# One state's product with C in four moved from VectorE to GpSimd

### What is the reference?

```python
dt = jax.nn.softplus(dt + dt_proj_b[None, :, None])
A = -jnp.exp(A_log)
def step(state, inp):
    d, b, c, u = inp
    dA = jnp.exp(d[..., None] * A)
    state = state * dA + (d * u)[..., None] * b[:, None, :]
    y = jnp.einsum('bdn,bn->bd', state, c)
    return (state, y)
...
y = y + D[None, :, None] * x
y = y * silu(z)
```

### What does the change do?

For the six steps j = 6, 10, 14, 18, 22 and 26, GpSimd makes the product with C, directly behind its product with B of step j + 2, which it issues at the start of head a = (j + 2) / 2. The product counts on a semaphore of its own, `c_pool`, and the count of `cmul` skips these steps. The scan of step j + 2, which writes the state's slot again, waits for `c_pool`, and so do the DMA that adds to y and the load of the rows of B and C of step j + 4.

```diff
+        c_pool = sem("c_pool")
+
+        def on_pool(j):
+            return j % 4 == 2 and 6 <= j <= 26
+
+        def c_pool_count(j):
+            return (j - 2) // 4
+
+        def cmul_count(j):
+            return j + 1 - sum(on_pool(k) for k in range(j + 1))
...
                     sp.wait_ge(dbu_done, j - 3)
-                    sp.wait_ge(cmul, j - 3)
+                    if on_pool(j - 4):
+                        sp.wait_ge(c_pool, c_pool_count(j - 4))
+                    else:
+                        sp.wait_ge(cmul, cmul_count(j - 4))
...
+            def times_c(j):
+                pool.wait_ge(scanned, j + 3)
+                pool.wait_ge(bc_load[2], 32 * (j // 4 + 1))
+                pool.wait_ge(y_summed, 16 * (j - 1))
+                pool.tensor_tensor(cstate[:, 0, :].rearrange("p (m t) -> p m t", t=CH),
+                                   state[:, 0, :].rearrange("p (m t) -> p m t", t=CH),
+                                   c_all[:, 2, :].unsqueeze(1).to_broadcast([P, DM, CH]), ALU.mult).then_inc(c_pool, 1)
+
             def add_y(s, half, j):
-                pool.wait_ge(cmul, j + 1)
+                if on_pool(j):
+                    pool.wait_ge(c_pool, c_pool_count(j))
+                else:
+                    pool.wait_ge(cmul, cmul_count(j))
...
                 if not first:
                     make_dbu(s, 0, loads, 2 * a)
+                if on_pool(2 * a - 2):
+                    times_c(2 * a - 2)
...
                 scan_parts(2 * a)
+                if on_pool(2 * a - 2):
+                    times_c(2 * a - 2)
                 past_q(p, i)
...
             def scan(s, j):
                 dve.wait_ge(da_done, j + 1)
                 dve.wait_ge(dbu_done, j + 1)
+                if on_pool(j - 2):
+                    dve.wait_ge(c_pool, c_pool_count(j - 2))
...
                             scan(0, j + 2)
                             for t in range(2):
                                 lo_v(t, PRE_UNITS + V_U + t, PRE_HI + PAIR_HI * p + 20 + t)
-                            times_c(2, j + 2, 32 * (p + 1))
```

### What does the profiler show before the change?

One profiled execution on the slowest core, in us unless ns is written; L12 is line 12 of the kernel. 1 busy time (PEld: TensorE's weight loads), 2 busy tenths in 40 slices (PEclk: granted clock), 3 DMA queues, 4 the chain that ended last, 5 costly groups with the idle time before them and its releaser, 6 DMA issues.

```text
span 628.7 us, 10479 instructions
## 1 busy us (share of the span) xinstructions
PE 573.0 (91%) x3588; PEld 503.0 (80%) x3588; DVE 427.7 (68%) x827; ACT 377.7 (60%) x880; POOL 427.9 (68%) x363
## 2 busy tenths in 40 slices
PE   6899898999999989999798765999999999999994
PEld 4658877988989889888698655878888888888884
DVE  3858899999898898998878973853333444433334
ACT  4789889777787777867877743464543332222222
POOL 5807965776888779873544868666887666666652
PEclk9989999999999999999989986999999999999998
DMA  6041373846847476573661576346543444343322
GB/s 239 1 151 60 84 175 81 185 87 145 180 110 172 108 172 162 140 169 79 168 171 37 142 184 154 103 143 163 150 146 99 110 116 116 107 108 106 108 57 67
DMA packets 40681, 79.45 MB, mean 126 GB/s; under 512 B 4564, under 2 KB 13148, under 8 KB 40508
## 3 DMA queue, kind: packets, MB, share of 16 engines
q1 hardware_dynamic: 35136, 60.64, 34.0%
q0 software_dynamic: 4880, 17.30, 14.2%
q10 hardware_dynamic: 620, 0.94, 0.7%
HBM read 59.47 MB, written 2.10 MB: 98 GB/s over the span
## 4 chain that ended last, share of the span: by engine, by line
PE 61%; DVE 16%; ACT 12%; issue 4%; DMA 3%; POOL 2%; SPq 0%; POOLq 0%; ACTq 0%; DVEq 0%
PE ring L1407 15%; PE ring L1408 14%; PE ring L1409 14%; PE acc L1407 5%; PE acc L1409 5%; PE acc L1408 5%; DVE state L1137 4%; ACT prob L789 2%; DMA y<-stage 2%; ACT prob L780 2%; DVE z_lo L1081 2%; ACT prob L787 2%; ACT prob L778 2%; DVE stage L1145 1%; DMA stage<-in_xT 1%
## 5 line engine op out<-in xcount | busy, mean ns | idle before, releaser
L1341 DVE TENSOR_TENSOR over_v_hi<-over_pT_hi,ring 128x512 f32<-128x512 f32 x56 | 38.4, 686 | 121.1 <-PE ring L1409 116.0
L505 POOL TENSOR_TENSOR dbu<-dtu,bc 128x1024 f32<-128x1024 f32 x32 | 81.4, 2546 | 23.4 <-DVE state L1137 22.0
L982 ACT ACTIVATE over_pT_hi<-ring 128x512 f32<-128x512 f32 x56 | 33.5, 599 | 97.0 <-PE ring L1409 95.2
L1407 PE MATMUL ring<-xT_hi,wqk_hi 128*128 128x512 f32 x208 | 84.0, 404 | 2.4 <-issue 1.5
L1408 PE MATMUL ring<-xT_lo,wqk_hi 128*128 128x512 f32 x208 | 82.1, 395 | 0.0
L1409 PE MATMUL ring<-xT_hi,wqk_lo 128*128 128x512 f32 x208 | 81.8, 393 | 0.0
L1137 DVE TENSOR_TENSOR_SCAN state<-da,dbu 128x1024 f32<-128x1024 f32 x32 | 77.0, 2407 | 0.9 <-ACT da L795 0.9
L1349 DVE TENSOR_TENSOR over_v_hi<-over_v_hi,over_v_lo 128x512 f32<-128x512 f32 x56 | 54.6, 979 | 12.8 <-DMA over_v_lo<-w_blocks 6.1
L1407 PE MATMUL ring<-xT_hi,over_u 128*128 128x512 f32 x144 | 58.4, 405 | 5.3 <-DVE over_v_hi L1341 5.1
L665 POOL TENSOR_TENSOR q_lo<-over_v_hi,q_hi 128x512 fp32r<-128x512 f32 x28 | 37.4, 1355 | 36.7 <-ACT q_hi L989 36.7
L513 POOL DMA_DIRECT2D y<-stage x32 | 28.7, 896 | 44.5 <-DVE stage L1145 22.8
(11 more groups left out here) (216 smaller groups left out, 1983.0 us busy)
## 6 DMA issues: line engine op xcount, KB each, us to landing
bc<-bc_dram SPq DMA_DIRECT2D x64, 256.0 KB, 4.4
y<-stage POOLq DMA_DIRECT2D x32, 512.0 KB, 7.0
over_v_lo<-w_blocks SPq DMA_DIRECT2D x16, 512.0 KB
over_v_lo<-w_blocks SPq DMA_DIRECT2D x24, 256.0 KB
wqk_raw<-in_wqk SPq DMA_DIRECT2D x18, 256.0 KB, 4.1
wv_raw<-in_wf SPq DMA_DIRECT2D x14, 256.0 KB, 3.1
wqk_raw<-in_wf SPq DMA_DIRECT2D x14, 256.0 KB, 2.7
dt<-in_wf SPq DMA_DIRECT2D x12, 256.0 KB, 3.2
```

The costliest lines, as they stand in the source:

```text
L505: pool.tensor_tensor(dbu[:, s % 2, :].rearrange("p (m t) -> p m t", t=CH), dtu[:, :, half * CH:(half + 1) * CH], b_all[:, s, :].unsqueeze( ...
L982: act.activation(silu_g[:, s], bank(2 + 2 * c), ACT.Silu).then_inc(silu_d, 1)
L1341: dve.tensor_tensor(hid[:, s], silu_g[:, s], bank(3 + 2 * c), ALU.mult).then_inc(hid_d, 1)
L1407: pe.matmul(dst, lhs[0], rhs[0], start=start and n == 0, stop=False, skip_group_check=True)
```

### What were the times without the change?

| what | before |
|---|---|
| median of 3 runs | 631.54 us (630.58 to 633.2) |
| the profiled execution's own time | 630.58 us |
| its span | 628.7 us |
| TensorE matmul busy | 573.0 us, 91% |
| VectorE busy | 427.7 us, 68% |
| ScalarE busy | 377.7 us, 60% |
| GpSimd busy | 427.9 us, 68% |
| product with C, line 1145, VectorE, x32 | 55.2 us, mean 1724 ns |
| product with B, line 505, GpSimd, x32 | 81.4 us, mean 2546 ns |
| chain that ended last: TensorE, VectorE, ScalarE | 61%, 16%, 12% |

### What happened to the run time?

Change in run time: +0.38%.

The kernel after takes 635.02 us (median of 20 runs, 631.44 to 638.62) against 632.96 us before (20 runs, 629.95 to 634.97). The ratio is 1.0038 with a 95% interval of 1.002 to 1.0056: slower by about 0.4%, which is 2.4 us by the ratio (the two medians are 2.1 us apart). The profiled execution after took 637.48 us, 6.9 us more than the one of before. It lies high in its own range, and that of before (630.58 us) low in its own, so the two traces show the places of the loss but overstate its size.

A forecast was written before the change was run, and what follows sets the result against it. TensorE was taken to set the time, VectorE counting only where TensorE waits for it. 0.8 + 2 x 0.3 = +1.4 us at most, less bank releases, gave +0.8 us: 632.3 us, range 629.5 to 635.0.

The forecast's parts named there:

- VectorE's relief at a pair's end wins TensorE nothing: Six pair ends: one product off VectorE at each (one costs 2.55 us) wins 0 us of TensorE time; VectorE waits for ScalarE.
- The rival: Head start up to 2.55 us per pair shortens later z_lo, q_lo waits, 0.5 us each: about 628.5 us; 0.08 for over 0.5% faster.
- the product with B moves onto VectorE's product with C in heads 4 and 6: Next product with B (135.38) moves to about 137.8, onto VectorE's at 137.68; softmax inverses behind it late, 0.3 us per head.
- heads 8 and 10 have only idle time to lose: No term for these heads: most of the six delays were put into GpSimd's idle time or buffers needed 10 us later.
- Most of the six delays run into GpSimd's idle time: GpSimd's added 2.40 us per product mostly falls into its idle time or buffers needed 10 us later; only two things felt.
- head 4 loses 0.8 us by GpSimd's quad product: Line 493 ends at 129.14 instead of 126.74; VectorE's line 1110 starts at 128.33; 0.8 us passes to k_lo, scan, z_lo.
- a little that earlier bank releases return: Unlocated deduction: earlier bank releases return a little, taking the sum from +1.4 us at most to +0.8 us.

### Why the forecast missed

The main cause: GpSimd's added work makes it later, so that its next product with B holds VectorE's product with C or scan, and what stands behind that holds TensorE, whose clock can then fall to 1.2 GHz. With GpSimd's product with B merely made twice, and VectorE keeping all its products, the kernel took 636.30 us, a ratio of 1.0055 (1.0023 to 1.0088); with the moved product cut to 8 of 512 tokens, so that GpSimd has next to no added work but all the waits of the change, it took 631.25 us, a ratio of 0.998 (0.9955 to 1.0005).

The forecast was 632.3 us, within 629.5 to 635.0, no difference that counts. Its steps, one by one:

- **That VectorE's relief at a pair's end wins TensorE nothing** held. VectorE waits for ScalarE instead: before, once for 0.71 us behind the product at 120.81 us; after, at the same place, for 0.67, 0.61, 0.67 and 0.96 us. The cut product (0.998) and the move in heads 4, 12 and 14 alone (633.05 us, 0.9994) show a gain of 0.2% at most as measured, within their intervals. The rival, relief that shortens the later waits to 628.5 us, or 0.5%, lies just outside the first of them.
- **That the product with B moves onto VectorE's product with C in heads 4 and 6, for 0.3 us each,** is the failing step. In head 4 nothing moved: GpSimd had waited 1.43 us behind its instruction on y, that wait took up the delay, its product with B came 0.05 us later (counted from scan 6), and VectorE's product took 1.22 us. In head 6 the two met, and the term was too small: the product with C went from 1.92 to 3.10 us, ScalarE waited 1.14 us for the softmax inverses behind it, TensorE waited 1.90 us in two pieces where it had waited 0.99, and the next scan got 0.90 us later, three times the term. The forecast had read that place off head 4, where the product had 1.2 us to itself and slack behind it. In head 6 it already took 1.92 us before the change: the slack was spent. Nor did the product with B move by the 2.4 us that were assumed, but by 1.0 us (counted from scan 11). That was worse: an instruction of VectorE is held by one of GpSimd that started ahead of it, and where VectorE started first GpSimd waited (before, its product with B at 236.52 us took 4.39 us, behind a scan begun at 236.14 us). By the forecast's own figures, 137.8 us for the product with B against 137.68 us for VectorE's, it would have been GpSimd that waits.
- **The clock behind such a wait** was missing from the sum. The waits of 0.81 and 1.09 us in head 6 were followed by some 3.5 us of TensorE at 1.2 GHz, which cost 1.7 us, more than the added wait. It is not certain to come: with the product with B made twice the same waits passed at full clock in the profiled execution, and the clock fell only later, at 269 us. What ties the falls to the waits is where they lie. Between 174 and 300 us, the traces of the five kernels with a loss (the full change; the products moved in heads 6 and 8 alone; in the other four heads; the next product with B held back; the product with B made twice) show them at 187 to 191, 228 to 229 or 265 to 269 us, just behind a product with C or scan in head 6, 7, 8 or 10 that GpSimd held. The traces of before, of the cut product and of the move in heads 4, 12 and 14 show none there. They have held instructions as well, at the pairs' ends (a scan of 4.14 us at 236 us with the cut product, a product of 3.37 us at 279 us before), where TensorE waits 0.9 us at most. Outside this stretch the clock falls in all eight traces, and not always at the same places (at 341 to 352 us in six of them, and not in that of before), so one trace against another says little of the whole. The tie was not tested apart from the waits.
- **That heads 8 and 10 have only idle time to lose** failed as well. "Most of the six delays run into GpSimd's idle time" left them out of the sum. In head 8 the product with B fell onto the scan, which took 4.12 us instead of 2.26; TensorE's wait grew by 0.4 us (1.31 to 1.70) and the clock behind it cost 1.7 us. With the product moved in heads 6 and 8 alone the kernel took 636.53 us (1.0058). In head 10 the profiled execution of the full change lost nothing, but with the product moved in the other four heads the product with C took 3.12 us there, and the kernel 633.64 us (1.0029).
- **That head 4 loses 0.8 us by GpSimd's quad product,** its instruction on y that VectorE needs next, was wrong: scan 7 came 0.04 us later, no more. GpSimd's instruction ahead of it took 1.91 us before, because VectorE's product held it, and 1.05 us once that product was gone. GpSimd, before and after:

```profile
122.36 1.91 POOL L490 TENSOR_SCALAR x_res<-x_res 128x1024 f32<-128x1024 f32 x1
...
127.55 1.05 POOL L503 TENSOR_SCALAR x_res<-x_res 128x1024 f32<-128x1024 f32 x1
```

So 0.9 us of the 2.4 were paid back, and the quad product, against scan 6, ended 1.5 us later and still in time. With the product with B made twice and VectorE's product left in, 1.0 us was lost there. The trade works both ways, and the forecast had counted one.

The sum of these terms was 1.4 us "at most", and "a little that earlier bank releases return" took it to +0.8 us; no run shows such a return. The measured difference is 2.4 us by the ratio. The kernel before has a median of 632.96 us in the 20 runs that it was compared in, 1.4 us above the three that the forecast started from, and that is the other half of the way to 635.02 us. The 7.0 us between the two spans overstate the change: 2.8 us of them arise before the first product moves.

How the loss divides between longer waits and slower clock can be estimated from the mean granted clock of every run. One minus it, times the span, is about the time that the clock cost a run. With the products moved in heads 6 and 8 alone that is 1.7 us more than before, of 3.8 us between the means (mean clock 0.970 against 0.9725); with the product with B made twice 1.4 us more, of 3.4 (0.969 against 0.971). Each of the two clock shares is uncertain by 0.8 to 0.9 us, so some two fifths by the clock is an estimate and not a result. What stays open is what decides, behind the same waits, whether the clock falls.

### What carries over to other kernels?

When work moves onto an engine that shares something with another, its own free time is not the price: look, at each place of the list behind it, at which instruction its displaced ones will meet, and at whether that one already takes longer than its undisturbed time (1.92 for 1.2 us here), for there the slack is spent. What counts is how much of the other engine's instruction is left when this one starts, so a small shift can cost more than a large one. Check every repetition of the place, not the roomiest. Putting the displaced instruction off further can be worse (640.46 us here), and moving the work only where nothing meets is free (633.05 us against 632.72) but wins nothing while the relieved engine is not what the others wait for.

### What did the runs show of the hardware?

In these rows a VectorE instruction with two inputs in SBUF isn't slowed beside GpSimd's product with B, it is held until that ends: a product of 1.2 us took 1.92 us with 0.8 us of GpSimd's instruction left at its start and 3.10 us with 2.0 us left, and a scan of 2.27 us took 4.12 with 2.0 us left. The Trainium skill, "SBUF — State Buffer", section "Who interferes with whom", says that a VectorE instruction with two SBUF inputs contends with a GpSimd instruction that reads SBUF, and one with at most one SBUF input, outside the 2-port perf modes, does not; `q_lo`, which reads PSUM and SBUF and takes 0.66 to 0.69 us with GpSimd busy or not, agrees.

Not expected: one VectorE product was held through three instructions that GpSimd had back to back and took 6.57 us instead of 1.22. Elsewhere the two took turns with no gap in GpSimd's list. In the kernel before VectorE's product got in between GpSimd's product with B, which ended at 186.12 us, and the next instruction, which took 2.27 us where the same one takes 1.3 us alone:

```profile
185.49 1.72 DVE L1145 TENSOR_TENSOR stage<-state,bc 128x1024 f32<-128x1024 f32 x1
...
186.09 2.27 POOL L654 TENSOR_TENSOR wqk_lo<-wqk_raw,wqk_hi 128x512 fp32r<-128x512 f32 x1
```

What decides between the two is not shown by these runs.
